# Square roots of the routing weights taken per expert tile, row writes in bursts of four, and new instruction orders

## The chip, the core and the metric

The kernel runs on one core of a Trainium2 chip. The core has five engines that the text speaks of: PE (matrix products and transposes), DVE (elementwise work and reductions), ACT (elementwise functions, rounding, some DMA issue), POOL (here: indirect DMAs that scatter and add rows), and SP (which only issues DMAs and reads a few numbers from a table). Each engine runs its own list of instructions in order; semaphores hold one engine back until another has come to a point. The metric is the device time of one execution in microseconds (us).

## The reference

4096 tokens (128 sequences of 32) of width 256 are first multiplied by a matrix of their sequence's condition. The result goes through a mixture of experts and is added to the input.

```python
wsel = jnp.take_along_axis(scores, topi, axis=1)            # 8 experts of 32, from 2 groups of 4
wsel = wsel / wsel.sum(-1, keepdims=True) * ROUTED_SCALE    # 2.5
cw = zeros((T, E)).at[arange(T)[:, None], topi].add(wsel)
x_lat = x @ fc1_w.T                                         # 256 -> 128
h = relu2(einsum('tl,eil->eti', x_lat, w1))                 # relu, squared
h = h * cw.T[:, :, None]
y_lat = einsum('eti,eli->tl', h, w2)
routed = y_lat @ fc2_w.T
shared = relu2(x @ shared_up_w.T) @ shared_down_w.T
```

`scores` is the sigmoid of the gate's product; a token's groups are the two with the largest sum of their two best biased scores.

## The kernel before

Every float32 product is done as three PE products of rounded parts: hi by hi, hi by lo, lo by hi. A value is rounded on ACT (hi), and DVE takes the difference (lo, the functions named `rest`).

**Stage 1** takes the tokens in eight blocks of 512: `project`, `gate_and_latent`, then the shared part in 16 units of 1024 columns, `shared_up(u)` and `shared_down(u)` on PE, with `relu_shared` and `square_shared` on ACT (`act_hi`, `act_full`) and `rest(u)` on DVE (`act_lo`). Routing runs beside it in five batches of 2, 2, 2, 1 and 1 blocks (`k` is the batch): DVE finds groups and experts (`group_scores`, `pick_groups`, `largest`, `mark`) and the weights (`combine_weights`), PE counts places (`rank(k)`), DVE turns them into row numbers (`slot_of_token`). A token goes to two groups, so POOL's `scatter(k)` writes each token's row twice: 32 tiles of 128 tokens by 2, 64 indirect DMAs of 128 rows to `rows_dram`. A row has 164 floats: 128 of the latent, and for each of four groups eight scales and the token's id (`payload`). `scatter(k)` waits for the scales (`s_ready`), the row numbers and the latent of its batch. The scales are square roots of the weights, since relu(h) times a root is squared afterwards; `roots(k)` takes them on DVE for a whole batch, by a start value from the bits and three Newton steps, ahead of `s_ready`.

When all ranks are counted, DVE's `tile_table` makes a table of where each expert tile lies. SP reads it word by word, writes four blocks of pad rows (L449), and waits for the pads and for all row writes before it loads the first tile's scales and ids (`load_sid(0)`, L409).

**Stage 2** has 19 expert tiles of up to 512 rows, each with the eight experts of one group in four units of two (`experts_up(i, u)` L735, `experts_down(i, u)` L756). For each tile: `load_sid` and `load_rows` (SP), `transpose_s` (PE, L709), `copy_s` and `store_s` (ACT, to `s_dram`), `load_scale` (SP, L442, each scale broadcast to all partitions), `relu_and_scale` (DVE, L1320), the two squares (ACT, L913 and L915), `rest` (DVE, L1052), the products, fc2, and an indirect add into the output on POOL (L565). The lists of all engines are written out by hand; at the change of stage the last shared units and the first tile's steps are interleaved.

The weights of a group are split into hi and lo on the chip in stage 1 and stored by `store_split` on SP; `splits_stored` waits for them.

Of the kernel before, what the change touches and what calls it, by code (L numbers as in the profile page):

```python
# [12 lines left out]
P = 128  # L13
# [25 lines left out]
SCORES_RING = 4  # L39

# [26 lines left out]
INVERSE_ROOT = float(0x5f3759df)  # L67
ROOT_STEPS = 3
WARM_UP = 80
DMA = 16  # L70
# [25 lines left out]
def adaln_ffn(nc, x, cond, cond_w, gate_b, ids, pad_rows, region, table_consts, up_w, down_w, rest_w, experts_raw, out):  # L96
# [11 lines left out]
    with ExitStack() as ctx:  # L108
# [40 lines left out]
        zero = sb("zero", [P, 1])  # L149
        table_load = sb("table_load", [P, 1])  # L150
# [4 lines left out]
        def w_slot(i, u):  # L155
# [4 lines left out]
            else:  # L160
# [6 lines left out]
        cw, clamped, root, squared = (s_t[:, n // 2, (n % 2) * NB * EXPERTS:(n % 2 + 1) * NB * EXPERTS]  # L167
                                      .rearrange("q (n e) -> q n e", e=EXPERTS) for n in range(4))
# [58 lines left out]
        rows_scattered = sem("rows_scattered")  # L227
# [34 lines left out]
        s_t_copied = sem("s_t_copied")  # L262
        y_hi_ready = sem("y_hi_ready")
# [9 lines left out]
        cw_ready = sem("cw_ready")  # L273
# [31 lines left out]

        def scatters(k):

            return FIRST_TILE[k + 1] * TOP_GROUPS * DMA

        @block.sync  # L310
        def _(sp):
# [142 lines left out]
            store_shared(5)  # L454
            sp.wait_ge(table_ready, 1)
            read_table(0)
            read_group(0)
# [3 lines left out]
            store_split(3)  # L461
            sp.wait_ge(pads_stored, GROUPS * DMA)
            sp.wait_ge(dummy_stored, DMA)
            sp.wait_ge(rows_scattered, scatters(BATCHES - 1))
            load_sid(0)
            load_rows(0)
            read_table(1)
            load_sid(1)
            load_rows(1)
            store_shared(6)  # L470
            for u in range(PAIRS):
                load_scale(0, u)
            read_group(1)
# [3 lines left out]
            for i in range(2, 4):  # L477
                read_table(i)
                load_sid(i)
# [26 lines left out]
        def _(pool):  # L506
# [4 lines left out]
            pool.wait_ge(const_step, 4)  # L511
# [22 lines left out]
            def scatter(k):  # L534
# [35 lines left out]
        def _(pe):  # L570
# [217 lines left out]
            gate_and_latent(2)  # L788
            shared_up(2)
            gate_and_latent(3)  # L790
            shared_up(3)
            project(4)
            shared_down(2)
            project(5)
            shared_down(3)
            rank(1)
# [6 lines left out]
            shared_up(6)  # L803
            shared_down(5)
# [3 lines left out]
            rank(2)  # L808
# [6 lines left out]
            shared_down(8)  # L815
            shared_up(10)
            shared_down(9)
            shared_up(11)
            rank(4)
            count_all()  # L820
# [35 lines left out]
        def _(act):  # L856
# [14 lines left out]
            def latent_and_scores(b):  # L871
# [3 lines left out]
                if b >= SCORES_RING:  # L875

                    act.wait_ge(cw_ready, BATCH_OF[b - SCORES_RING] + 1)
# [45 lines left out]

            def copy_s(i):
# [40 lines left out]
            latent_and_scores(2)  # L965
            relu_shared(2)
            square_shared(2)
            latent_and_scores(3)
# [3 lines left out]
            round_projection(5)  # L972
            latent_and_scores(4)
            round_weights(1)
# [8 lines left out]
            latent_and_scores(6)  # L983
            relu_shared(7)
            round_projection(7)
            square_shared(7)
            latent_and_scores(7)
            round_weights(2)
# [484 lines left out]
```

## Time and profile before

| | us |
|---|---|
| median of three executions | 441.94 |
| lowest, highest | 438.12, 442.09 |
| the profiled execution's own time | 439.32 |
| its span, first to last instruction | 437.5 |

| engine | busy us | share of the span |
|---|---|---|
| PE | 389.4 | 89% |
| DVE | 307.2 | 70% |
| ACT | 253.5 | 58% |
| POOL | 195.7 | 45% |

A share is a mean over two stages and the seam between them, so the rows below are read by stretch. A row of a timeline gives its start, its length, engine, line, operation, what is written and read, and in brackets how long the engine had been idle before it and what ended that.

### The profile page before, as it was taken

To read this page: it belongs to the slowest core of one execution; us is meant where nothing else is said; L and a number is where in the kernel's file an instruction comes from. 1 tells how busy PE (TensorE), PEld (TensorE's weight loads), DVE (VectorE), ACT (ScalarE), POOL (GpSimd) and SP (SyncE) were. 2 spreads that over 40 slices of the span, in tenths; PEclk is the share of its full clock that TensorE was granted. 3 is DMA by queue.
4 is the path that set the end of the run, shared out by engine and by line. 5 is a ranking of instruction groups with operands and counts; after the bars stand their busy time and mean duration, and the time that the engine had idled before them with its cause. 6 is when DMAs were issued, how large, how long until landed. Compare 5 with 4: busy or idle time off the path is not lost. (4 is left out here: it accounts for less than half of the span.)

```text
span 437.5 us, 7018 instructions
## 1 busy us (share of the span) xinstructions
PE 389.4 (89%) x2261; PEld 338.9 (77%) x2261; DVE 307.2 (70%) x581; ACT 253.5 (58%) x330; POOL 195.7 (45%) x153
## 2 busy tenths in 40 slices
PE   8797998999989929799999999999999999999720
PEld 8787988999979818588888888888878888888610
DVE  0247897999998823587877877877878778777400
ACT  1363261734654521677787777787776877877410
POOL 5000056767776700005335654536544556335562
PEclk9998999999999988899999999999999999999955
DMA  6991191663662688778999998999999989996432
GB/s 173 252 301 58 61 358 63 226 219 102 221 243 99 183 269 254 234 244 226 290 290 280 282 278 228 218 223 300 353 353 248 211 200 291 362 288 130 63 39 33
DMA packets 66825, 95.65 MB, mean 219 GB/s; under 512 B 19359, under 2 KB 48150, under 8 KB 66198
## 3 DMA queue, kind: packets, MB, share of 16 engines
q1 hardware_dynamic: 52786, 79.81, 56.0%
q0 software_dynamic: 13296, 15.08, 20.2%
q8 instruction: 18, 0.29, 0.3%
q10 hardware_dynamic: 708, 0.32, 0.3%
q14 instruction: 17, 0.14, 0.1%
HBM read 94.48 MB, written 30.18 MB: 285 GB/s over the span
## 5 line engine op out<-in xcount | busy, mean ns | idle before, releaser
L565 POOL DMA_INDIRECT out_x<-res,sid_sb x70 | 120.1, 1715 | 159.3 <-DMA out_x<-res,sid_sb 72.4
L1052 DVE TENSOR_TENSOR act_lo<-act_full,act_hi 128x1024 fp32r<-128x1024 f32 (+3 forms) x92 | 105.7, 1149 | 22.5 <-ACT act_full L915 18.4
L1320 DVE SCALAR_TENSOR_TENSOR scaled<-h_banks,cond_bd 128x1024 f32<-128x1024 f32 (+3 forms) x76 | 86.4, 1137 | 38.1 <-PE h_banks L735 37.9
L544 POOL DMA_INDIRECT rows_dram<-payload,slot_idx x64 | 68.7, 1073 | 54.1 <-DVE payload L1193 30.6
L735 PE MATMUL h_banks<-xc_hi,w_ring 128*128 128x512 f32 (+1 forms) x272 | 87.1, 402 | 2.2 <-issue 0.6
L913 ACT ACTIVATE act_hi<-scaled 128x1024 fp32r<-128x1024 f32 (+3 forms) x76 | 75.0, 986 | 1.4 <-ACT s_t L928 0.7
L756 PE MATMUL y_banks<-act_hi,w_ring 128*128 128x512 f32 (+1 forms) x272 | 72.4, 389 | 3.5 <-ACT act_hi L913 3.5
L915 ACT ACTIVATE act_full<-scaled 128x1024 f32<-128x1024 f32 (+3 forms) x76 | 74.7, 983 | 0.0
L756 PEld LDWEIGHTS y_banks<-act_hi,w_ring 128*128 128x128 f32 x272 | 50.8, 191 | 14.6 <-ACT act_hi L913 3.6
L735 PEld LDWEIGHTS h_banks<-xc_hi,w_ring 128*128 128x128 f32 x272 | 46.1, 190 | 13.1 <-issue 4.5
L735 PE MATMUL h_banks<-xc_lo,w_ring 128*128 128x512 f32 (+1 forms) x136 | 52.7, 387 | 0.0
L949 ACT ACTIVATE res<-t_banks 128x512 f32<-128x512 f32 (+1 forms) x36 | 21.1, 586 | 49.1 <-PE t_banks L774 39.2
L683 PE MATMUL y_banks<-small_hi,act_hi 128*128 128x256 f32 x128 | 38.5, 301 | 6.6 <-DVE act_lo L1052 6.6
L756 PE MATMUL y_banks<-act_lo,w_ring 128*128 128x512 f32 (+1 forms) x136 | 41.5, 387 | 0.2 <-DVE act_lo L1052 0.2
L683 PE MATMUL y_banks<-small_hi,act_lo 128*128 128x256 f32 x128 | 37.5, 293 | 0.0
L683 PE MATMUL y_banks<-small_lo,act_hi 128*128 128x256 f32 x128 | 37.5, 293 | 0.0
L887 ACT ACTIVATE scaled<-h_banks 128x1024 f32<-128x1024 f32 x16 | 16.4, 1023 | 28.4 <-PE h_banks L665 28.1
L683 PEld LDWEIGHTS y_banks<-small_hi,act_hi 128*128 128x128 f32 x128 | 25.9, 203 | 8.0 <-issue 7.7
L756 PEld LDWEIGHTS y_banks<-act_lo,w_ring 128*128 128x128 f32 x136 | 25.4, 190 | 6.0 <-DVE act_lo L1052 0.9
L735 PEld LDWEIGHTS h_banks<-xc_lo,w_ring 128*128 128x128 f32 x136 | 25.7, 189 | 5.5
L683 PEld LDWEIGHTS y_banks<-small_hi,act_lo 128*128 128x128 f32 x128 | 26.0, 203 | 0.2
L683 PEld LDWEIGHTS y_banks<-small_lo,act_hi 128*128 128x128 f32 x128 | 25.9, 202 | 0.0
(180 smaller groups left out, 668.3 us busy)
## 6 DMA issues: line engine op xcount, KB each, us to landing
w_ring<-w_dram SPq DMA_DIRECT2D x68, 512.0 KB
cond_bd<-s_dram SPq DMA_DIRECT2D x64, 512.0 KB, 5.7
w_dram<-w_ring SPq DMA_DIRECT2D x8, 1024.0 KB, 7.2
x_in<-in_x SPq DMA_DIRECT2D x8, 512.0 KB, 6.5
res<-in_experts_raw SPq DMA_DIRECT2D x4, 1024.0 KB, 10.3
out_x<-x_in SPq DMA_DIRECT2D x8, 512.0 KB, 3.8
rows_sb<-rows_dram SPq DMA_DIRECT2D x16, 256.0 KB, 5.0
rows_dram<-in_pad_rows SPq DMA_DIRECT2D x5, 328.0 KB, 4.5
```

What stands on the lines that cost most here:

```text
L544: pool.indirect_dma_start(rows_dram, bass.IndirectOffsetOnAxis(ap=slot_idx[:, which, n:n + 1], axis=0), payload[:, n, :], None).then_inc(r ...
L565: pool.indirect_dma_start(out, bass.IndirectOffsetOnAxis(ap=sid_sb[:, i % SID_RING, j, GROUP_SIZE:PER_GROUP], axis=0), res[:, i % 2, j * H ...
L683: last = pe.matmul(y_banks[:, j * H:(j + 1) * H], v, w, start=slot == 0 and j % 2 == 0 and n == 0, stop=slot == 1 and j % 2 == 1 and n == ...
L735: last = pe.matmul(h_banks[:, s, m * BANK:m * BANK + SIZE[i]], w, v, start=n == 0, stop=n == 2)
L756: last = pe.matmul(y, w, v, start=u == 0 and n == 0 and m == 0, stop=u == PAIRS - 1 and n == 2 and m == 1)
L887: act.activation(scaled[:, u % 2, :], h_banks[:, slot_of["u", u], :], ACT.Relu).then_inc(relu_ready, 1)
L913: act.activation(pair(act_hi, i, u), pair(scaled, i, u), ACT.Square).then_inc(act_hi_ready, 1)
L915: act.activation(pair(act_full, i, u), pair(scaled, i, u), ACT.Square).then_inc(act_full_ready, 1)
L949: act.activation(res[:, i % 2, part * BANK:part * BANK + n], t_banks[:, 1, 0:n], ACT.Copy)\
L1052: dve.tensor_tensor(lo, full, hi.bitcast(f32), ALU.subtract).then_inc(act_lo_ready, 1)
L1320: dve.scalar_tensor_tensor(pair(scaled, i, u), h, 0.0, scale, ALU.max, ALU.mult).then_inc(scaled_ready, 1)
```

## The change

Six things are done at once:

- `roots(k)` is gone. `combine_weights(k)` writes the weights straight into `payload` and raises `s_ready`; it has one more small product (by 2.5).
- The roots are taken per expert tile, after `load_sid(i)`: `seed_root(i)` on ACT (a square root with a tiny bias) and `root_of_scales(i)` on DVE (one Newton step in four dependent instructions, in place). `transpose_s(i)` waits for that. ACT's square root needs its function table, so a 128x1 square root stands behind `square_shared(8)` to load it.
- Row writes come in bursts of two tiles, four writes, with two semaphores in turn; a burst waits for the burst before the last, so at most eight are under way. Before, only batches 0 and 1 waited once each, for the eight writes just issued and all ahead of them.
- SP reads the table for tile 0 first, waits for the pads and rows, and loads sid and rows of the first tiles before it issues weights, scales and the last `store_split`.
- PE's list: `gate_and_latent(3)`, `rank(1)`, `rank(2)`, `rank(4)` and `count_all` earlier; `transpose_s(0)` ahead of `shared_up(15)`; `transpose_s(1)` ahead of `shared_down(15)`.
- ACT's and DVE's lists follow; `tile_table` stands right behind `rest(10)` instead of behind `rest(12)`.

```diff
@@ scatter (POOL)
-                    if n == FIRST_TILE[k] + BT and k < 2:
-                        pool.wait_ge(rows_scattered, TOP_GROUPS * n * DMA)
+                    burst = n // BURST
+                    if n % BURST == 0 and burst >= 2:
+                        pool.wait_ge(rows_scattered[burst % 2], burst // 2 * BURST * TOP_GROUPS * DMA)
...
-                            payload[:, n, :], None).then_inc(rows_scattered, DMA)
+                            payload[:, n, :], None).then_inc(rows_scattered[burst % 2], DMA)
@@ transpose_s (PE)
-                pe.wait_ge(sid_loaded[i % SID_RING], (i // SID_RING + 1) * DMA)
+                pe.wait_ge(roots_ready, i + 1)
@@ PE's list, its end
             shared_down(13)
+            transpose_s(0)
             shared_up(15)
-            transpose_s(0)
-            shared_down(SHARED_UNITS - 2)
             transpose_x(0)
-            shared_down(SHARED_UNITS - 1)
+            shared_down(14)
+            transpose_s(1)
+            shared_down(15)
             experts_up(0, 0)
-            transpose_s(1)
+            transpose_s(2)
             experts_up(0, 1)
-            transpose_s(2)
@@ new on ACT
+            def seed_root(i):
+                if i == 0:
+                    act.wait_ge(const_step, 5)
+                else:
+                    act.wait_ge(roots_ready, i)
+                act.wait_ge(sid_loaded[i % SID_RING], (i // SID_RING + 1) * DMA)
+                act.activation(root_seed[:, 0:ROWS_OF[i], :],
+                               sid_sb[:, i % SID_RING, 0:ROWS_OF[i], 0:GROUP_SIZE].bitcast(f32),
+                               ACT.Sqrt, bias=tiny[:, :]).then_inc(seed_ready, 1)
@@ the tile loop on ACT
                 if i + 3 < X_TILES:
                     store_s(i + 3)
+                if i + 4 < X_TILES:
+                    seed_root(i + 4)
@@ new on DVE (roots(k), 12 instructions a batch, is removed)
+            def root_of_scales(i):
...
+                dve.reciprocal(inverse, seed).then_inc(root_step, 1)
...
+                dve.tensor_tensor(guess, scales, inverse, ALU.mult).then_inc(root_step, 1)
...
+                dve.scalar_tensor_tensor(inverse, guess, -0.5, inverse, ALU.mult, ALU.mult).then_inc(root_step, 1)
...
+                dve.scalar_tensor_tensor(scales, inverse, 1.5, guess, ALU.add, ALU.mult).then_inc(roots_ready, 1)
@@ DVE's list, its end
             rest(10)
...
+            tile_table()
             rest(11)
...
             rest(13)
-            rest_of_weights(3)
+            root_of_scales(0)
             add_shared(6)
             rest(14)
+            root_of_scales(1)
+            root_of_scales(2)
+            rest_of_x(0)
             rest(15)
```

SP's list where the first expert tile's loads stand, before: tile 0's scales and ids (`sid_sb`) come behind weights and the last split (`w_dram<-w_ring`); two table reads (TENSOR_LOAD) go ahead of each later tile's load.

```order
L423 DMA w_ring<-w_dram 128x1024
L370 DMA w_dram<-w_ring 512x1x512 [waits w_lo,w_hi] x2
L409 ISA [waits rows_scattered,dummy_stored,pads_stored]
L409 DMA sid_sb<-rows_dram 128x4x9
L402 REGISTER_ALU
L402 DMA rows_sb<-rows_dram 128x4x128
L393 TENSOR_LOAD table
```

The same place of SP's list after the change.

```order
L447 DMA rows_dram<-in_pad_rows 16x5248
L391 TENSOR_LOAD table [waits table_ready]
L391 ISA x2
L392 TENSOR_LOAD table
L392 ISA x2
L407 ISA [waits rows_scattered0,rows_scattered1,dummy_stored,pads_stored]
L407 DMA sid_sb<-rows_dram 128x4x9
L400 REGISTER_ALU
L400 DMA rows_sb<-rows_dram 128x4x128
L391 TENSOR_LOAD table
```

The first load stands directly behind the pads and the first table read; weights, splits and scales moved behind the loads of four tiles.

ACT's list at the end of the shared part, before: the last relu (L887) and squares (L893, L896), then the copies of the transposed scales (L928) with their stores (L935), the rounding of x (L922), and the first expert's square (L913).

```order
L887 ACTIVATE scaled<-h_banks 128x1024 [waits act_full_ready,up_ready]
L893 ACTIVATE act_hi<-scaled 128x1024 [waits down_done,relu_ready]
L896 ACTIVATE act_full<-scaled 128x1024 [waits act_lo_ready]
L928 ACTIVATE s_t<-t_banks 36x128 [waits s_transposed]
L935 DMA s_dram<-s_t 4x9x128 [waits s_t_copied]
L922 ACTIVATE xc_hi<-t_banks 128x512 [waits x_transposed]
L928 ACTIVATE s_t<-t_banks 36x128 [waits s_transposed]
L935 DMA s_dram<-s_t 4x9x128 [waits s_t_copied]
L928 ACTIVATE s_t<-t_banks 36x128 [waits s_stored0,s_transposed]
L935 DMA s_dram<-s_t 4x9x128 [waits s_t_copied]
L913 ACTIVATE act_hi<-scaled 128x1024 [waits down_done,scaled_ready]
```

The same place after the change, from the squares of unit 14 on (relu L885, squares L891 and L894, seeds L928, copies L936, stores L943).

```order
L894 ACTIVATE act_full<-scaled 128x1024 [waits act_lo_ready]
L936 ACTIVATE s_t<-t_banks 36x128 [waits s_transposed]
L943 DMA s_dram<-s_t 4x9x128 [waits s_t_copied]
L928 ACTIVATE root_seed<-sid_sb,tiny 128x32 [waits sid_loaded1,roots_ready]
L928 ACTIVATE root_seed<-sid_sb,tiny 128x32 [waits sid_loaded2,roots_ready]
L885 ACTIVATE scaled<-h_banks 128x1024 [waits act_full_ready,up_ready]
L920 ACTIVATE xc_hi<-t_banks 128x512 [waits x_transposed]
L891 ACTIVATE act_hi<-scaled 128x1024 [waits down_done,relu_ready]
L894 ACTIVATE act_full<-scaled 128x1024 [waits act_lo_ready]
L936 ACTIVATE s_t<-t_banks 36x128 [waits s_transposed]
L943 DMA s_dram<-s_t 4x9x128 [waits s_t_copied]
L936 ACTIVATE s_t<-t_banks 36x128 [waits s_stored0,s_transposed]
```

The seeds of tiles 1 and 2 stand ahead of the last relu, and the copies of their scales behind the last squares.

## Rows read from the trace of the kernel before

**Rows 1.** Windows by stage: us, busy (instructions) of each engine, PEclk, DMA share, GB/s.

```profile
150.00:190.00 40.00, 28.96 (x149) 23.51 (x148) 18.42 (x17) 15.89 (x21) 2.21 (x2) 0.87 0.79 246
...
190.00:410.00 220.00, 217.88 (x1116) 182.60 (x1115) 173.92 (x174) 166.42 (x225) 108.25 (x63) 1.00 0.95 260
```

**Rows 2.** PE timeline at the change of stage: start, us, engine, line [wait ended by].

```profile
155.01 0.39 PE L665 MATMUL h_banks<-xc_lo,small_hi 128*128 128x512 f32 x1
...
163.77 0.40 PE L709 MATMUL t_banks<-ident,sid_sb 128*36 128x128 f32 x1 [8.37 <-DMA sid_sb<-rows_dram]
...
171.58 0.63 PE L735 MATMUL h_banks<-xc_hi,w_ring 128*128 128x512 f32 x2
...
176.47 0.29 PE L709 MATMUL t_banks<-ident,sid_sb 128*36 128x128 f32 x1 [1.85 <-DMA sid_sb<-rows_dram]
...
181.16 0.74 PE L756 MATMUL y_banks<-act_lo,w_ring 128*128 128x512 f32 x2 [0.18 <-DVE act_lo L1052]
```

**Rows 3.** POOL: first and last row write (timeline), all 64 (costliest groups).

```profile
58.11 1.10 POOL L544 DMA_INDIRECT rows_dram<-payload,slot_idx  x1 [28.33 <-DVE payload L1193]
...
150.55 1.96 POOL L544 DMA_INDIRECT rows_dram<-payload,slot_idx  x1 [0.30 <-issue]
...
L544 POOL DMA_INDIRECT rows_dram<-payload,slot_idx x64 | 68.7, 1073 | 54.1 <-DVE payload L1193 30.6 <-issue 18.0 <-DMA rows_dram<-payload,slot_idx 4.5
```

**Rows 4.** DVE timeline: routing of the first batch, later unit 10 and tile table.

```profile
48.21 0.42 DVE L1167 SCALAR_TENSOR_TENSOR s_t<-rows_sb,total 128x256 f32<-128x256 f32 x1
...
56.74 0.43 DVE L1193 TENSOR_TENSOR payload<-s_t 128x256 f32<-128x256 f32 x1
...
130.14 1.21 DVE L1052 TENSOR_TENSOR act_lo<-act_full,act_hi 128x1024 fp32r<-128x1024 f32 x1
...
142.74 0.14 DVE L1228 COPY counts<-t_banks 1x4 f32<-1x4 f32 x1
```

**Rows 5.** ACT timeline: a table load, two shared relus, a gap in a tile.

```profile
0.76 1.28 ACT L862 ACT_TABLE_LOAD   x1 [0.76 <-PEq L1463]
...
90.62 1.03 ACT L887 ACTIVATE scaled<-h_banks 128x1024 f32<-128x1024 f32 x1 [3.43 <-PE h_banks L665]
...
117.80 1.03 ACT L887 ACTIVATE scaled<-h_banks 128x1024 f32<-128x1024 f32 x1 [3.69 <-PE h_banks L665]
...
204.75 0.60 ACT L949 ACTIVATE res<-t_banks 128x512 f32<-128x512 f32 x1 [1.28 <-PE t_banks L774]
```

**Rows 6.** SP's queue, timeline: issues around the first tile, a later load.

```profile
144.18 5.67 SPq L449 DMA_DIRECT2D rows_dram<-in_pad_rows  x4
...
157.20 1.15 SPq L409 DMA_DIRECT2D sid_sb<-rows_dram  x1
...
173.94 2.49 SPq L409 DMA_DIRECT2D sid_sb<-rows_dram  x2
...
196.28 0.59 SPq L409 DMA_DIRECT2D sid_sb<-rows_dram  x1
```

**Rows 7.** Source view, issue to landing: scales and ids (L409), broadcast scales (L442).

```profile
DMA to landing us min/median/max: 2.2/4.2/8.2
...
DMA to landing us min/median/max: 2.8/5.7/9.1
```

**Rows 8.** PE timeline: a shared down product after an idle stretch.

```profile
36.68 0.36 PE L683 MATMUL y_banks<-small_hi,act_hi 128*128 128x256 f32 x1 [2.98 <-DVE act_lo L1052]
...
37.47 0.42 PE L683 MATMUL y_banks<-small_hi,act_hi 128*128 128x256 f32 x1
...
40.67 0.37 PE L683 MATMUL y_banks<-small_hi,act_hi 128*128 128x256 f32 x1
```

**Rows 9.** DVE timeline: the first expert tile, and a later one.

```profile
173.17 1.23 DVE L1320 SCALAR_TENSOR_TENSOR scaled<-h_banks,cond_bd 128x1024 f32<-128x1024 f32 x1 [0.16 <-PE h_banks L735]
...
179.88 1.22 DVE L1052 TENSOR_TENSOR act_lo<-act_full,act_hi 128x1024 fp32r<-128x1024 f32 x1 [4.00 <-ACT act_full L915]
...
206.14 1.23 DVE L1320 SCALAR_TENSOR_TENSOR scaled<-h_banks,cond_bd 128x1024 f32<-128x1024 f32 x1 [1.10 <-PE h_banks L735]
```

More of the change, by code:

```diff
@@ L39 @@
 SCORES_RING = 4
+BURST = 2
 SLOTS = TOKENS * TOP_GROUPS
@@ L149, in adaln_ffn @@
         zero = sb("zero", [P, 1])
+        tiny = sb("tiny", [P, 1])
+        root_seed, seed_inverse, root_first = (
+            sb(n, [P, BT, GROUP_SIZE]) for n in ("root_seed", "seed_inverse", "root_first"))
         table_load = sb("table_load", [P, 1])
@@ L452, in splits_stored @@
                     sp.wait_ge(w_stored[slot][w], GROUPS // 2 * DMA)
-            store_shared(5)
             sp.wait_ge(table_ready, 1)
             read_table(0)
+            sp.wait_ge(pads_stored, GROUPS * DMA)
+            sp.wait_ge(dummy_stored, DMA)
+            for parity in range(2):
+                sp.wait_ge(rows_scattered[parity], TILES // 2 * TOP_GROUPS * DMA)
+            load_sid(0)
+            load_rows(0)
+            for i in range(1, 4):
+                read_table(i)
+                load_sid(i)
+            load_rows(1)
+            store_shared(5)
             read_group(0)
@@ L460, in _ @@
                 load_weights(0, u)
[L461 to L470, printed above, removed]
             for u in range(PAIRS):
                 load_scale(0, u)
+            store_split(3)
+            store_shared(6)
             read_group(1)
@@ L983, in _ @@
             latent_and_scores(6)
+            round_weights(2)
             relu_shared(7)
+            square_shared(7)
             round_projection(7)
-            square_shared(7)
             latent_and_scores(7)
-            round_weights(2)
             relu_shared(8)
             square_shared(8)
+            act.wait_ge(table_loaded, 1)
+            act.activation(table_load[:, :], zero[:, :], ACT.Sqrt).then_inc(table_loaded, 1)
             relu_shared(9)
             square_shared(9)
-            round_weights(3)
             relu_shared(10)
             square_shared(10)
+            round_weights(3)
             relu_shared(11)
             square_shared(11)
-            for u in range(12, SHARED_UNITS):
-                relu_shared(u)
-                square_shared(u)
+            relu_shared(12)
+            square_shared(12)
+            relu_shared(13)
+            square_shared(13)
+            seed_root(0)
+            relu_shared(14)
+            square_shared(14)
             copy_s(0)
             store_s(0)
+            seed_root(1)
+            seed_root(2)
+            relu_shared(15)
             round_x(0)
-            for i in range(1, 3):
-                copy_s(i)
-                store_s(i)
+            square_shared(15)
+            copy_s(1)
+            store_s(1)
+            copy_s(2)
+            store_s(2)
             square(0, 0)
+            seed_root(3)
             for i in range(X_TILES):
@@ new lines, in root_of_scales @@
+            def root_of_scales(i):
+                scales = sid_sb[:, i % SID_RING, 0:ROWS_OF[i], 0:GROUP_SIZE].bitcast(f32)
+                seed, inverse, guess = (t[:, 0:ROWS_OF[i], :] for t in (root_seed, seed_inverse, root_first))
+                dve.wait_ge(seed_ready, i + 1)
+                dve.wait_ge(sid_loaded[i % SID_RING], (i // SID_RING + 1) * DMA)
+                if i > 0:
+                    dve.wait_ge(roots_ready, i)
+                dve.reciprocal(inverse, seed).then_inc(root_step, 1)
+                dve.wait_ge(root_step, 3 * i + 1)
+                dve.tensor_tensor(guess, scales, inverse, ALU.mult).then_inc(root_step, 1)
+                dve.wait_ge(root_step, 3 * i + 2)
+                dve.scalar_tensor_tensor(inverse, guess, -0.5, inverse, ALU.mult, ALU.mult).then_inc(root_step, 1)
+                dve.wait_ge(root_step, 3 * i + 3)
+                dve.scalar_tensor_tensor(scales, inverse, 1.5, guess, ALU.add, ALU.mult).then_inc(roots_ready, 1)
@@ L1431, in _ @@
                     rest(unit_of(i + 1, 0))
+                if i + 4 < X_TILES:
+                    root_of_scales(i + 4)
             rest_of_y(X_TILES - 1)
```

120 lines of the change are left out of this document (46 added, 74 removed).

## The prediction

> **What bounds the kernel now.** I read the windows by stage first, then PE's timeline at the change of stage, then what PE waits for. From 190 to 410 us PE is busy 217.88 of 220 us at the full granted clock [rows 1]: the expert tiles run at PE's pace, and work on other engines costs nothing there as long as it stays in their gaps. Between 150 and 190 us PE is busy 28.96 of 40 us, at a granted clock of 0.87 [rows 1]. That hole of 11 us is where a new order can win. PE's timeline says what ends it: the last shared up product starts at 155.01, and then PE stands 8.37 us for the first tile's scales and ids (sid_sb), and 1.85 us more for the third tile's at 176.47 [rows 2]. So the end of the kernel hangs on when the rows are in DRAM. The list that puts them there is POOL's: 64 row writes from 58.11 to 150.55 + 1.96 = 152.51 us [rows 3]. Its first write waits 28.33 us for the payload of the first batch [rows 3], which DVE finishes at 56.74 + 0.43 = 57.17 [rows 4]. The rest is nearly bare issue: 68.7 us of work, 18.0 of issue gaps, and some 7.7 of waits that make up the 94.4 [rows 3].
>
> **The scatter's start.** The combine weights start at 48.21 [rows 4]; between them and the payload stand, in before, an add, a weight split and twelve links for the roots. They go. What is left is one 128x8 product by 2.5 (about 0.2 us, my estimate, far under the 0.43 of a 128x256 form) and the product itself, 0.43 [rows 4]: ready at 48.85, 8.3 us earlier. The first write came 0.94 us after its payload, so it starts at 49.8.
>
> **The scatter's length.** Issue and gaps stay: 68.7 + 18.0 = 86.7 us, 1.35 us a write [rows 3]. The list starts earlier, but the third batch's scores do not: POOL has done 32 writes at 49.8 + 32 x 1.35 = 93, while the up product ahead of that batch's ranks ends at 90.62 [rows 5], with ranks, slots and weights still to come. I take a wait of 3 us (bounds 0 and 6; in before all waits for DVE after the first one are 30.6 - 28.33 = 2.3 [rows 3]). The new waits: a burst of four writes now waits for the burst before the last, whose last write was issued 5 writes, 6.7 us, ahead. In before each of two waits was for the write issued just ahead, and the two took 4.5 us [rows 3], so such a write lands some 2.3 us after its issue: the new waits are worth 0, and up to 4 us if a few of them land as late as the slowest rows of [rows 7] (8.2). The list ends at 49.8 + 86.7 + 3 = 139.5 instead of 152.5, and has landed by 142.
>
> **The other condition for sid0.** The first load also waits for the pad rows. Their list starts when the tile table's first links are done: the table began at 142.74 [rows 4], and SP issued the four pads from 144.18 to 149.85 [rows 6], the last landing some 4 us later, 11 us behind the table's first link. The new list has the table right behind the rest of unit 10, which ended at 130.14 + 1.21 = 131.35 [rows 4]; so pads are in at 142.7, and SP issues sid0 at about 143 instead of 157.20 [rows 6].
>
> **The first roots.** sid0 lands 4.2 us later by the median, 6.6 as it did in before (157.20 to 163.77 [rows 2, 6]): 147.2 to 149.6. Seed: one small ACT step. Root: four dependent links of 128x32, no more than 4 x 0.43 = 1.7 us [rows 4], nearer half of that, since the form is an eighth as wide. Both stand in order behind unit 13, so they are done at 150 to 151.5. PE comes to transpose_s(0) just ahead of the last up product, which now ends at 155.4 as before (155.01 + 0.39): no wait is left. If sid0 came 3 us later still, PE would begin to feel it.
>
> **The next three tiles.** SP is in order: after sid0 and rows0 (1.2 us each by the first issue of [rows 6]) come three pairs of table reads with a load each. Two loads of 0.59 with one pair of reads between them are 2.49 us long [rows 6], so a pair and its load cost 2.49 - 0.59 = 1.9; sid1, sid2 and sid3 go out at 147.3, 149.2 and 151.1. sid2 is in by 155.3, before ACT needs to turn to relu(15).
>
> **From up(15) to the experts.** ACT: relu(15) and two squares at 1.03 [rows 5] and a half-wide x rounding, 3.6 us: 159.0. DVE's rest(15), 1.21 [rows 4]: 160.2. PE's last shared down product, 24 products at 0.13 (37.47 - 36.68 over six [rows 8]): 163.3, and up(0,0) follows, at 171.58 in before [rows 2]. relu(0,0) starts 1.6 us behind it (173.17 - 171.58 [rows 2, 9]) and ends at 166.1; copy_s(2) and its store, two small ACT steps, stand ahead of the squares and follow transpose_s(2), just behind up(0,0): ACT is free at about 166.3. The two squares end at 168.3, act_lo's link at 169.5. In before that link waited 4.00 us for ACT [rows 9], which stood at copy_s(2) behind the late third transpose; that wait goes too. PE's act_lo part starts at 169.5 instead of 181.16 [rows 2]: **11.7 us earlier**. From there the pitch is the old one, and all that follows moves alike.
>
> **What is given back.** PE still idles about 1.5 us before the last down product and as much before the first expert's. After an idle of 2.98 us the trace shows 16 products at the lower of the two clocks, 0.21 us apart ((40.67 - 37.47) / 15) where 0.13 is usual: 1.4 us [rows 8]. Bounds 0 and 2.8 (twice); I take 1.4. Net **10.3 us**.
>
> **Costs that lie under cover.** The second table load is 1.28 us [rows 5] and sits behind square_shared(8), where ACT idled 3.69 us for PE [rows 5]: 0; without the cover 1.3, and a gain of 9.0. The Trainium skill (ScalarE: Activation LUTs, What ACT_TABLE_LOAD costs) puts every switch to another set at about 2.66 us with its drain; by it the step still fits into 3.69, but without the cover the gain would be 7.6. Which of the two holds, no row of this kernel shows. In the steady tiles each new seed is one small ACT step and each root four DVE links, 0.9 us (bounds 0.4 and 1.7) a tile. DVE idles 1.10 us for PE before a relu [rows 9] and is busy 173.92 of 220 us, ACT 166.42 [rows 1]; 19 tiles' links add 17 us to DVE's 46 idle ones. Taken as 0. If the cover were gone, the links would cost 19 x 0.9 = 17 us.
>
> **A late store_split.** It now stands behind load_scale(0), and SP waits for it before weights, rows and scales of later tiles. 2 MB of scales and 2 MB of splits at 246 / 0.79 = 311 GB/s [rows 1] take 13.5 us: from 156 to about 170, and scale(1,0) goes out at 171, landing 2.8 to 5.7 us later [rows 7]: 174 to 177. It is wanted at about 175 by a relu two units ahead of its product, with some 3 us to spare: 0, and up to 2 us at the long end. The Trainium skill (DMA: Bandwidth & Descriptors, Where 436 GB/s comes from) puts the limit of one core's traffic with its DRAM at about 358 GB/s; by it the 4 MB would take 11.7 us, the long end would shrink to nothing, and rival B below would keep 0.16 instead of 0.18. The row's lower rate, of this very stretch, is the one I use.
>
> **Rivals.** (A) As above: 10.3 us gained, less if scatter waits or the split cost some: **0.62**. (B) The scatter or SP's chain eats half. For it: three ends meet near 143 (writes, pads, table reads), and each us of sid0 or sid2 beyond 3 of slack goes to PE one to one. Three bursts that land in 8.2 us, and a split 2 us late, give 6 back: 4 to 7 gained, 433 to 436.5: **0.18**. (C) The change doesn't reach its end: 14 burst waits of 1 us each, or a scatter bound by the later batches (the last batch's payload moves only with PE's units), leave sid0 within 3 us of 157: no change, within 1%: **0.10**. Against it: once it has started, POOL's list waits for DVE only 2.3 us in before. (D) Slower: the scales reach every tile late. seed_root(i+4) stands in ACT's in-order list; where its load has not landed, ACT stops, and PE behind it. The load goes out 7.2 us ahead of the gap in which the seed would stand (196.28 [rows 6], to 204.75 - 1.28 [rows 5]), and that gap is 1.28 us long, of which the seed takes some 0.3: a landing of 8.2, the slowest of [rows 7], just does. It decides once landings pass about 9 us on most of the 19 tiles: at 1 us each 19 lost, 8.7 net, about 448. No row shows such a landing: **0.07**. (E) Over 15 gained, if the clock never falls and the later batches come early: **0.03**.
>
> **Numbers.** The profiled execution took 439.32 us (span 437.5 and 1.82 around it): 429.0 by the sum. The other three gave 438.12, 441.94 and 442.09; the mean of all four is 440.4, and 10.3 less is 430.1. I forecast **430**. The likeliest case alone spans 425 to 433.5 (gain 15 to 7); B reaches 436.5 and the near end of C 437.5. About 1% (4.4 us) is what a measurement of this kernel can tell from no change. Faster by more: A, B's larger part, E, 0.81; within it 0.13; slower 0.06.
>
> **What would show it.** First row write near 49.8 and the last before 143; no long wait of a row write for rows_dram; sid0 issued near 143; PE's wait for sid_sb (8.37 + 1.85 us [rows 2]) gone and none for roots in its place; the first expert's act_lo part on PE near 169 to 171; the stretch of PE at full load as long as before. Wrong if ACT or DVE idles for sid_sb from tile to tile, if PE's share after the first tile falls under 99%, or if the last write ends after 147.

## The result, and the profile after

| | before | after |
|---|---|---|
| median of ten executions each, us | 439.72 | 433.31 |
| lowest, highest | 436.63, 443.89 | 430.86, 438.70 |
| profiled execution's span | 437.5 | 430.2 |

The ratio is 0.9853, with a 95% interval of 0.9807 to 0.9900: 6.4 us faster, 4.4 to 8.5. The profiled execution gained 7.3. The forecast was 430, a gain of 10.3. Line numbers of the changed kernel differ: POOL's row write is L543, sid's load L407, the scales' transpose L707, the expert products L733 and L754, the relu with scales L1335, the split's store L368, the broadcast load L440.

Windows by stage of the changed kernel, columns as in [rows 1]; the last row is one of the tiles alone.

```profile
150.00:190.00 40.00, 35.12 (x186) 29.07 (x184) 27.11 (x39) 23.52 (x33) 0.00 (x0) 0.96 0.83 269
190.00:410.00 220.00, 213.42 (x1102) 179.24 (x1102) 179.82 (x227) 164.71 (x235) 117.09 (x65) 1.00 0.95 254
205.00:400.00 195.00, 192.56 (x984) 161.36 (x982) 164.32 (x205) 149.84 (x210) 103.66 (x57) 1.00 0.97 264
```

The hole of 11 us [rows 1] has shrunk to 4.9 us (40 - 35.12). In the tiles PE is still full, 192.56 of 195 us (before 193.06 in the same window); the share from 190 to 410 is lower mainly because the products now run out earlier (from 400 to 410 PE is busy 5.97 us, before 9.83).

PE's timeline at the change of stage, to be held against [rows 2].

```profile
152.08 0.27 PE L707 MATMUL t_banks<-ident,sid_sb 128*36 128x128 f32 x1
160.70 0.55 PE L682 MATMUL y_banks<-small_hi,act_hi 128*128 128x256 f32 x1 [2.18 <-DVE act_lo L1073]
166.45 0.27 PE L707 MATMUL t_banks<-ident,sid_sb 128*36 128x128 f32 x1
171.29 0.74 PE L754 MATMUL y_banks<-act_lo,w_ring 128*128 128x512 f32 x2 [0.76 <-DVE act_lo L1073]
176.29 0.70 PE L733 MATMUL h_banks<-xc_hi,w_ring 128*128 128x512 f32 x2 [1.06 <-issue]
179.13 0.27 PE L707 MATMUL t_banks<-ident,sid_sb 128*36 128x128 f32 x1
192.80 0.27 PE L707 MATMUL t_banks<-ident,sid_sb 128*36 128x128 f32 x1
```

Both waits for sid_sb (8.37 and 1.85 us [rows 2]) are gone, and the first expert's act_lo part starts at 171.29 instead of 181.16: 9.9 us earlier. But transpose_s(3) to transpose_s(4), the last two rows, takes 13.67 us, where before took 12.47. The relu of tile 1's first unit and these two transposes, in the kernel before:

```profile
187.35 1.22 DVE L1320 SCALAR_TENSOR_TENSOR scaled<-h_banks,cond_bd 128x1024 f32<-128x1024 f32 x1 [0.63 <-PE h_banks L735]
...
188.53 0.27 PE L709 MATMUL t_banks<-ident,sid_sb 128*36 128x128 f32 x1
...
201.00 0.27 PE L709 MATMUL t_banks<-ident,sid_sb 128*36 128x128 f32 x1
```

The same relu of the changed kernel shows why: DVE stood idle 2.39 us ahead of it, though its h_banks were there some 1.8 us earlier. That is an estimate: their products start at 176.29, and in tile 0 the relu starts 1.6 us behind the start of its own (165.06, 166.65).

```profile
179.70 1.23 DVE L1335 SCALAR_TENSOR_TENSOR scaled<-h_banks,cond_bd 128x1024 f32<-128x1024 f32 x1 [2.39 <-issue]
```

SP's queue, timeline, and the landing of the split stores between 150 and 190 us (source view).

```profile
132.82 5.06 SPq L447 DMA_DIRECT2D rows_dram<-in_pad_rows  x4
...
144.12 0.67 SPq L407 DMA_DIRECT2D sid_sb<-rows_dram  x1
...
156.39 1.77 SPq L440 DMA_DIRECT2D cond_bd<-s_dram  x4
158.27 1.61 SPq L368 DMA_DIRECT2D w_dram<-w_ring  x2
159.93 1.34 SPq L361 DMA_DIRECT2D out_x<-x_in  x1
170.69 1.16 SPq L421 DMA_DIRECT2D w_ring<-w_dram  x4
...
174.04 1.90 SPq L440 DMA_DIRECT2D cond_bd<-s_dram  x3
```

```profile
DMA to landing us min/median/max: 11.3/11.3/11.3
```

SP issues no transfer between 161.3 and 170.7. What its list waits for there is the split it issued at 158.27, which takes 11.3 us behind the broadcast scales of tile 0. Only then come tile 1's scales, at 174.04, and the relu that needs them at 179.70. The trace does not name the releaser of that relu ([2.39 <-issue]); e3, e5 and e12 below test it.

POOL's row writes, timeline: the first, those that waited for a burst over 1 us, and the last.

```profile
48.61 1.04 POOL L543 DMA_INDIRECT rows_dram<-payload,slot_idx  x1 [19.53 <-DVE payload L1191]
...
62.73 0.96 POOL L543 DMA_INDIRECT rows_dram<-payload,slot_idx  x1 [2.97 <-DMA rows_dram<-payload,slot_idx]
...
86.03 0.97 POOL L543 DMA_INDIRECT rows_dram<-payload,slot_idx  x1 [2.03 <-DMA rows_dram<-payload,slot_idx]
...
120.89 0.97 POOL L543 DMA_INDIRECT rows_dram<-payload,slot_idx  x1 [2.37 <-DMA rows_dram<-payload,slot_idx]
...
141.44 0.97 POOL L543 DMA_INDIRECT rows_dram<-payload,slot_idx  x1 [0.30 <-issue]
```

The list starts 9.5 us earlier than in [rows 3] and ends at 142.41, 10.1 us earlier.

### The profile page after: what moved, and what is told of

It reads as the page before. It is cut to its first block and busy times, and to the rows that moved or that the text cites. A ratio compares the mean times of both kernels' runs of the same rounds, so it can differ in the third digit from the quotient of the medians.

```text
span 430.2 us, 7101 instructions
## 1 busy us (share of the span) xinstructions
PE 388.1 (90%) x2261; PEld 338.1 (79%) x2261; DVE 303.2 (70%) x602; ACT 258.9 (60%) x351; POOL 200.1 (47%) x154
## 5 line engine op out<-in xcount | busy, mean ns | idle before, releaser
L564 POOL DMA_INDIRECT out_x<-res,sid_sb x70 | 124.9, 1785 | 157.3 <-DMA out_x<-res,sid_sb 72.1
L1335 DVE SCALAR_TENSOR_TENSOR scaled<-h_banks,cond_bd 128x1024 f32<-128x1024 f32 (+3 forms) x76 | 86.4, 1137 | 25.7 <-PE h_banks L733 23.2
L733 PE MATMUL h_banks<-xc_hi,w_ring 128*128 128x512 f32 (+1 forms) x272 | 86.7, 401 | 3.5 <-issue 1.5
L543 POOL DMA_INDIRECT rows_dram<-payload,slot_idx x64 | 68.2, 1065 | 45.2 <-DVE payload L1191 19.8
L754 PE MATMUL y_banks<-act_hi,w_ring 128*128 128x512 f32 (+1 forms) x272 | 71.2, 384 | 3.9 <-ACT act_hi L911 3.9
L913 ACT ACTIVATE act_full<-scaled 128x1024 f32<-128x1024 f32 (+3 forms) x76 | 74.7, 983 | 0.0
L754 PEld LDWEIGHTS y_banks<-act_hi,w_ring 128*128 128x128 f32 x272 | 50.2, 188 | 14.3 <-ACT act_hi L911 4.0
L733 PEld LDWEIGHTS h_banks<-xc_hi,w_ring 128*128 128x128 f32 x272 | 45.9, 189 | 14.7 <-issue 5.8
L733 PE MATMUL h_banks<-xc_lo,w_ring 128*128 128x512 f32 (+1 forms) x136 | 52.4, 385 | 0.0
L754 PE MATMUL y_banks<-act_lo,w_ring 128*128 128x512 f32 (+1 forms) x136 | 41.6, 388 | 1.4 <-DVE act_lo L1073 1.4
L885 ACT ACTIVATE scaled<-h_banks 128x1024 f32<-128x1024 f32 x16 | 16.3, 1022 | 26.3 <-PE h_banks L664 26.0
L754 PEld LDWEIGHTS y_banks<-act_lo,w_ring 128*128 128x128 f32 x136 | 25.2, 190 | 7.4 <-DVE act_lo L1073 2.5
L733 PEld LDWEIGHTS h_banks<-xc_lo,w_ring 128*128 128x128 f32 x136 | 25.6, 188 | 5.5
```

The source lines that it names most:

```text
L543: pool.indirect_dma_start(rows_dram, bass.IndirectOffsetOnAxis(ap=slot_idx[:, which, n:n + 1], axis=0), payload[:, n, :], None).then_inc(r ...
L564: pool.indirect_dma_start(out, bass.IndirectOffsetOnAxis(ap=sid_sb[:, i % SID_RING, j, GROUP_SIZE:PER_GROUP], axis=0), res[:, i % 2, j * H ...
L733: last = pe.matmul(h_banks[:, s, m * BANK:m * BANK + SIZE[i]], w, v, start=n == 0, stop=n == 2)
L754: last = pe.matmul(y, w, v, start=u == 0 and n == 0 and m == 0, stop=u == PAIRS - 1 and n == 2 and m == 1)
L885: act.activation(scaled[:, u % 2, :], h_banks[:, slot_of["u", u], :], ACT.Relu).then_inc(relu_ready, 1)
L913: act.activation(pair(act_full, i, u), pair(scaled, i, u), ACT.Square).then_inc(act_full_ready, 1)
```

## The experiments

Where a kernel isn't named, the edit is made in the changed one. "sid0 issued" is the start of SP's load of the first tile's scales and ids; "tile 1" is the start of the relu of tile 1's first unit; "3 to 4" is transpose_s(3) to transpose_s(4). All times in us; these three columns are read from one profiled execution each. The ratio is to the kernel before, timed on the same chip; the chips differ between groups of runs, so kernels are compared by it.

| kernel | median | ratio (95%) | sid0 issued | tile 1 | 3 to 4 |
|---|---|---|---|---|---|
| changed | 433.31 | 0.985 (0.981 to 0.990) | 144.12 | 179.70 | 13.67 |
| e1 no burst waits | 438.16 | 0.994 (0.991 to 0.998) | 148.15 | 184.77 | 19.37 |
| e2 roots back, dead | 444.91 | 1.012 (1.005 to 1.018) | 154.32 | 190.90 | 14.90 |
| e3 split ahead of scales | 430.62 | 0.976 (0.970 to 0.982) | 145.27 | 177.68 | 12.49 |
| e4 SP order of before | 445.85 | 1.012 (1.006 to 1.018) | 150.86 | 193.99 | 12.53 |
| e5 scales of tile 1 first | 431.41 | 0.980 (0.976 to 0.984) | 142.81 | 175.25 | 12.53 |
| e6 e1 and e5 | 432.66 | 0.984 (0.978 to 0.990) | 148.84 | 180.98 | 12.51 |
| e7 no roots after tile 3 | 433.43 | 0.986 (0.981 to 0.991) | 144.03 | 179.70 | 17.94 |
| e8 PE's end of before | 434.69 | 0.989 (0.983 to 0.995) | 143.14 | 181.57 | 12.52 |
| e9 before, new SP order | 445.60 | 1.014 (1.009 to 1.019) | 152.74 | 189.72 | 20.66 |
| e10 before, bursts | 440.38 | 1.001 (0.996 to 1.005) | 157.61 | 187.58 | 12.48 |
| e11 e9, split early | 437.87 | 0.996 (0.991 to 1.000) | 155.41 | 187.14 | 12.47 |
| e12 split issued by ACT | 430.24 | 0.977 (0.971 to 0.983) | 146.21 | 180.00 | 12.48 |

**e1: are the burst waits on the path?**

```diff
-                    if n % BURST == 0 and burst >= 2:
-                        pool.wait_ge(rows_scattered[burst % 2], burst // 2 * BURST * TOP_GROUPS * DMA)
+                    if n == FIRST_TILE[k] + BT and k < 2:
+                        for parity in range(2):
+                            pool.wait_ge(rows_scattered[parity], n // 2 * TOP_GROUPS * DMA)
```

> The changed kernel, with the waits of bursts taken out and the two waits of before put back (batches 0 and 1 wait once, for all writes ahead). Theory (the row writes are no longer on the path): three burst waits of 2.97, 2.03 and 2.37 us go, two others come back, so the last write ends some 3 us earlier than 142.4 and sid0 goes out near 141, but transpose_s(0) stays at about 152 and the time at 433 within 1.5 us. Rival (the scatter still sets the seam): each us of sid0 comes back, time 428 to 430.

Both were wrong: it is slower, 0.994. POOL's first wait for rows grew to 7.62 us, since the ninth write had to see all eight ahead of it land, not the first four only; SP had issued a split at 51.03 and raw weights at 52.45. The last write ended at 146.5, and sid0 went out 4 us later, not 3 earlier.

```profile
66.06 1.49 POOL L543 DMA_INDIRECT rows_dram<-payload,slot_idx  x1 [7.62 <-DMA rows_dram<-payload,slot_idx]
```

At transpose_s(0) that cost PE a wait of 1.2 us, and in tile 1 a second and longer one (PE's timeline):

```profile
152.11 0.29 PE L707 MATMUL t_banks<-ident,sid_sb 128*36 128x128 f32 x1 [1.18 <-DVE sid_sb L1209]
...
187.18 1.22 PE L754 MATMUL y_banks<-act_lo,w_ring 128*128 128x512 f32 x2 [4.18 <-DVE act_lo L1073]
```

That suggests a second chain that starts with sid0: sid0, scales of tile 0, split, its landing, scales of tile 1. e5 and e6 test it.

**e5: the scales of tile 1 ahead of the wait for the split.**

```diff
             store_split(3)
             store_shared(6)
+            load_scale(1, 0)
+            load_scale(1, 1)
             read_group(1)
             splits_stored(1)
...
-                        load_scale(i + 1, u)
+                        if i > 0 or u > 1:
+                            load_scale(i + 1, u)
```

> The changed kernel; on SP two of the four broadcast loads of tile 1's scales go ahead of the wait for the split (splits_stored(1)), nothing else. Theory (the split's landing holds SP until 170.7, and that wait makes tile 1's first relu late by 2.4 us): the idle goes, transpose_s(3) to transpose_s(4) takes about 12.5 instead of 13.7 us, relu(0,0) stays at 166.7, time 430 to 432. Rival (DVE's own links make tile 1 late): the pitch stays at 13.7 and the time at 433.

As expected: the scales go out at 165.19 instead of 174.04, the relu waits only for PE, and 3 to 4 is 12.53.

```profile
165.19 1.81 SPq L440 DMA_DIRECT2D cond_bd<-s_dram  x2
```

```profile
175.25 1.22 DVE L1338 SCALAR_TENSOR_TENSOR scaled<-h_banks,cond_bd 128x1024 f32<-128x1024 f32 x1 [0.63 <-PE h_banks L736]
```

**e6: the same edit on e1.**

> The same edit on the kernel without burst waits (438.2 us). Theory (what that kernel lost is SP's late chain: sid0 4 us later, so the split 4 us later, so tile 1's scales 4 us later): most comes back, 432 to 434, with sid0 still near 148 and PE's wait of 4.2 us for act_lo in tile 1 gone. Rival (crowded row writes cost something else, in the tiles too): still 436 or more.

432.66 against 438.16 (0.978 to 0.990 against 0.991 to 0.998): with sid0 as late as in e1 (148.84), the wait in tile 1 is gone, though PE still waits 1.07 us at transpose_s(0). Most of what e1 lost went through the split. The rival falls.

**e3 and e12: other places for the split.** e3 stores it on SP ahead of read_group(0); in e12 ACT issues the two stores behind seed_root(0), and SP's store_split(3) is left out.

```diff
 # e3, SP
             load_rows(1)
+            store_split(3)
             store_shared(5)
...
-            store_split(3)
             store_shared(6)
 # e12, ACT
             seed_root(0)
+            for w in range(2):
+                act.wait_ge(w_lo, 2 * 3 + w + 1)
+                act.wait_ge(w_hi, 2 * 3 + w + 1)
+                act.dma_start(w_dram[SPLIT_ORDER[3], :, :, w], w_ring[:, 1, :, w].bitcast(f32)).then_inc(w_stored[1][w], DMA)
```

> The changed kernel with store_split(3) on SP moved from behind load_scale(0) to ahead of read_group(0). Theory (SP stood from 159.9 to 170.7 for the split, so the broadcast scales of tile 1 came 2.4 us late): that idle of DVE at relu(1,0) goes, the pitch from transpose_s(3) to transpose_s(4) falls from 13.7 to about 12.5, time 1 to 2 us lower, 431 to 432. Rival (the split's 2 MB now delay load_scale(0)): relu(0,0) later than 166.65 by 2 to 4 us, time 434 to 437.

> The changed kernel, the split's two stores issued by ACT right behind seed_root(0), where ACT idled 1.43 us for PE, instead of by SP behind the scales. Theory: issued near 148, landed near 156, so neither tile 0's scales (which came 1.7 us late with the split just ahead of them) nor SP's later list wait; relu(0,0) at 166.7 or earlier, transpose_s(3) to (4) 12.5 us; time 429 to 431. Rival (the split's 2 MB delay the scales of tiles 1 and 2, wanted by seeds at 154.0 and 155.6): transpose_s(1) later than 158.3 by over 1 us, 431 to 434.

e3 gained what was expected in tile 1 (12.49) and paid part of the rival's price in tile 0: the relu stood 1.92 us for tile 0's scales, and up(0,2) waited for that late relu:

```profile
167.74 0.70 PE L733 MATMUL h_banks<-xc_hi,w_ring 128*128 128x512 f32 x2 [1.68 <-DVE scaled L1335]
```

e12 has neither wait, but its third sid load came later (transpose_s(1) waited 0.45 us), and its first relu came at 168.69, not by 166.7, behind products at the lower clock (see the last section). The three versions, 430.2 to 431.4, are faster than the kernel before. Their medians are 1.9 to 3.1 us below the changed kernel's too, but the interval of each overlaps its own (0.981 to 0.990), so that gain is likely and shown by none of them alone; their order is open. e5 is the smallest edit.

**e2 and e4: one part undone.** e2 puts eleven DVE links a batch, of the old roots' forms, back ahead of the payload; their result is unused. e4 gives SP its old list.

```diff
 # e2, in combine_weights, ahead of the payload (clamped, root, squared are scratch)
+                step(dve.tensor_scalar(clamped[:, 0:NT[k], :], work[:, 0:NT[k], :], TINY, None, ALU.max))
...
+                for _ in range(3):
+                    step(dve.tensor_tensor(squared[:, 0:NT[k], :], root[:, 0:NT[k], :], root[:, 0:NT[k], :], ALU.mult))
...
 # e4, SP
+            store_shared(5)
             sp.wait_ge(table_ready, 1)
             read_table(0)
+            read_group(0)
...
+            store_split(3)
             sp.wait_ge(pads_stored, GROUPS * DMA)
```

> The changed kernel with eleven dead DVE links a batch ahead of the payload, the same forms and sizes as the roots of before (their result is not used). It takes back the earlier start of the scatter and DVE's relief, and leaves all orders. Theory (the seam's gain comes from the earlier end of the scatter, with about 3 us of slack at transpose_s(0)): first write near 53.5, last near 147.5, sid0 near 149.5, PE waits 3 to 6 us at transpose_s(0); time 436 to 440. Rival (the new orders give the gain): time stays at 433 within 1.5 us.

> The changed kernel with SP's list around the first tile as in before: weights and the last split ahead of the wait for the scatter, table reads and loads of tiles 2 and 3 behind load_scale(0). Theory: sid0 goes out near 146 to 148 and lands behind the split, 152 to 154, sid2 and sid3 come 15 us later than now, near 167; PE waits for roots at transpose_s(0) and transpose_s(2), 6 to 9 us in all, time 438 to 442: most of the gain gone. Rival (only the scatter's end counts): sid0 and time as now, 433 within 1.5 us.

e2 lost 11.6 us, not 3 to 6, and not where the theory put it: transpose_s(0) waited for nothing, but came at 163.47 instead of 152.08. With the links back, PE does less in stage 1 (the windows from 50 to 150 us of e2 and of the changed kernel):

```profile
50.00:150.00 100.00, 90.38 (x589) 83.43 (x589) 84.03 (x309) 46.27 (x54) 66.89 (x63) 0.93 0.56 188
```

```profile
50.00:150.00 100.00, 96.21 (x669) 88.69 (x670) 73.45 (x270) 52.52 (x62) 67.08 (x63) 1.00 0.59 197
```

PE is busy 5.8 us less there, on 589 products instead of 669 and at a granted clock of 0.93 instead of 1.00. So the new order of routing rests on the DVE time that the roots left. How e2's loss divides between idle PE, the lower clock and the later scatter (its last write ended at 151.25) stays open.

e4 lost more than expected (445.85, not 438 to 442) and is slower than the kernel before. PE waits 11.4 us, not 6 to 9: at transpose_s(0) and, since ACT stands in order at seed_root(2), whose scales SP loads only at 168.94, at transpose_s(1), not at transpose_s(2) (PE's waits, us in all, times, longest).

```profile
PE t_banks L709 <- DVE xc_lo L1341: 6.6, 1, 6.6
PE t_banks L709 <- DVE sid_sb L1211: 4.8, 1, 4.8
```

**e9, e10, e11: one part alone, in the kernel before.** e9 has only the new SP list, e10 only the new burst waits, e11 is e9 with the split ahead of read_group(0).

> The kernel before, with nothing but SP's list around the first tile as in the changed kernel (pads and rows awaited first, loads of tiles 0 to 3, then weights, scales, the last split). Theory (half of the seam's loss is the split ahead of sid0 in SP's queue): the last row write stays at 152.5, sid0 goes out near 155 instead of 157.2 and lands in 3 to 4 us instead of 6.6, PE's wait of 8.4 us falls to 3 to 5 and the one of 1.85 goes; 3 to 6 us faster than before, ratio 0.986 to 0.993. Rival (the order pays only with the earlier scatter): within 1 us of before.

> The kernel before, with nothing but the new burst waits of the row writes. Theory (a burst waits only while the split's and raw weights' transfers crowd the rows, 53 to 65, 82 to 92 and 113 to 123 us; before's own two waits of 1.64 and 2.90 us are of the same kind): waits of 2 to 8 us in all instead of 4.5, last write within 3 us of 152.5, time within 1% of before. Rival (the bursts alone give the gain): ratio 0.985.

> The kernel before with the new SP order of the last run but one (1.014 of before), and the split moved ahead of read_group(0), behind the loads of tiles 0 to 3. Theory (that order gained 7.7 us at the seam, 173.4 against 181.2 for the first expert's act_lo part, and lost 10.8 by the late split: scales of tile 1 came after 189 and skipped weight loads held PE 2.3 and 3.2 us): PE's wait of 6.1 us for act_lo and those for w_ring fall to 2 us or less in all, time 433 to 436, ratio 0.983 to 0.991. Rival (the order alone costs, wherever the split stands): 1.00 or more.

e10: no difference; three burst waits of 4.3 us in all, the last write issued at 151.4. e9 is the most telling miss: it did at the seam what the theory said, and was slower (PE's timeline; here L754 and L707 as above).

```profile
155.18 0.29 PE L707 MATMUL t_banks<-ident,sid_sb 128*36 128x128 f32 x1 [1.21 <-DMA sid_sb<-rows_dram]
...
173.43 0.74 PE L754 MATMUL y_banks<-act_lo,w_ring 128*128 128x512 f32 x2 [0.75 <-DVE act_lo L1050]
...
192.12 1.22 PE L754 MATMUL y_banks<-act_lo,w_ring 128*128 128x512 f32 x2 [6.11 <-DVE act_lo L1050]
...
204.13 0.27 PE L707 MATMUL t_banks<-ident,sid_sb 128*36 128x128 f32 x1
```

The act_lo part is 7.7 us earlier than in [rows 2], and transpose_s(4) is 3.1 us later than the 201.00 of before. Tile 1's relu stood 10.73 us: scales behind the split. PE also waited 2.25 and 3.24 us for weight loads (w_ring). These loads are conditional; a tile whose weights are already on the core skips the transfer, but PE still waits for the load's semaphore, which comes in SP's order (the first was issued at 163.57, and PE went on at 163.94). In e11 the split no longer holds tile 1 (12.47), but skipped weight loads and scales of tile 0 stand behind it, and the expected 4 to 7 us came to 1.8 with an interval that reaches 1.000. So neither of the two places tried is good while the scatter ends at 151 to 153.

```profile
169.26 1.19 PE L733 MATMUL h_banks<-xc_hi,w_ring 128*128 128x512 f32 x2 [4.90 <-DMA w_ring<-w_dram]
...
177.12 0.70 PE L733 MATMUL h_banks<-xc_hi,w_ring 128*128 128x512 f32 x2 [2.19 <-DVE scaled L1318]
```

**e7: what the roots cost in the tiles.** seed_root and root_of_scales are left out for tiles 4 to 18, so those tiles' hidden values are scaled by the weights, not their roots; their `transpose_s` waits for the load of sid again.

```diff
-                if i + 4 < X_TILES:
-                    seed_root(i + 4)
...
-                if i + 4 < X_TILES:
-                    root_of_scales(i + 4)
```

> The changed kernel with seed_root and root_of_scales left out for tiles 4 to 18, whose scales are then the plain weights; tiles 0 to 3 keep theirs. 15 tiles lose one ACT step and four DVE links, 0.3 and 0.9 us each. Theory (they lie in gaps): time within 1 us of 433. Rival (they cost PE some 0.1 us a tile, and explain the last us that the gain lost between tile 4 and the end): 431 to 432, and the distance from transpose_s(4) to the last transpose falls by over 1 us.

The time is the same. From transpose_s(4) to the last one (tile 18) it took 186.46 us (193.75 to 380.21), the changed kernel 186.94 (192.80 to 379.74), before 186.37 (201.00 to 387.37): 0.5 us for fifteen tiles, in one profiled execution each. The same run holds a second finding: its PE came to tile 1 three microseconds earlier (transpose_s(3) at 175.81, not 179.13), and the relu of tile 1 still started at 179.70.

```profile
179.70 1.22 DVE L1336 SCALAR_TENSOR_TENSOR scaled<-h_banks,cond_bd 128x1024 f32<-128x1024 f32 x1 [5.68 <-issue]
```

**e8: PE's order at the end of stage 1 as before.**

```diff
-            transpose_s(0)
             shared_up(15)
+            transpose_s(0)
+            shared_down(14)
             transpose_x(0)
-            shared_down(14)
-            transpose_s(1)
             shared_down(15)
             experts_up(0, 0)
-            transpose_s(2)
+            transpose_s(1)
             experts_up(0, 1)
+            transpose_s(2)
```

> The changed kernel with PE's list at the end of stage 1 as in before: transpose_s(0) behind the last up product, transpose_s(1) and (2) behind the first and second expert's. Theory (the root of tile 0 has time to spare there, so the place of the transposes is worth little once sid0 is early; the store of tile 0's scales comes 3 us later, and SP issues the broadcast loads that much later): 0 to 3 us slower, 433 to 436. Rival (the earlier transposes carry the gain): 438 or more.

1.4 us slower in the median, within what was expected, and the intervals overlap: with an early sid0 the place of the transposes is worth little. PE comes to tile 1 later here (transpose_s(3) at 182.74), so its relu at 181.57 waits only for PE (0.62 us), and the late split costs nothing (12.52).

## Why the prediction was right, and what it had wrong

**Scatter's start.** Forecast 49.8, came at 48.61. Right: the roots left the chain ahead of the payload.

**Scatter's length.** This step missed twice, in opposite ways, so that its end came close by luck. The wait for the third batch, taken as 3, did not come. The burst waits, taken as 0 with at most 4, were 8.0 in five waits, 7.4 of it in the three shown. The landing of some 2.3 us that was read from before's two waits is not that of every write: the first burst, whose last write was issued at 53.50, was not all in before 62.7. Each of the three long waits ends 10 to 12 us behind SP's issue of a split (52.46, 74.12, 109.69), with raw weights right behind it, and the DMA share is 1.05 from 56 to 64 us and 1.02 from 76 to 84. That this traffic holds the rows up is argued from these times; no run takes it away. The list ended at 142.41 instead of 139.5; sid0 went out at 144.12 instead of 143, but the four sid loads landed in 2.2 to 3.4 us, where 4.2 to 6.6 had been taken.

**The seam.** No wait for sid0 or its root at transpose_s(0), a down product behind 2.18 us of idle at the lower clock, and the act_lo part at 171.29 where the sum gave 169.5 + 1.4 = 170.9. Right, with the size.

**The late split** is the step that failed: a mechanism named, and its size set too low. It was taken as 0, up to 2 us at the long end: scales out at 171, in by 174 to 177, with 3 us to spare. They went out at 174.04, since weights, rows and a store of the output stand ahead of them behind the split, and the relu started at 179.70, 35.6 us after sid0. It keeps that distance in e7 (35.7) and nearly in e1, e2 (36.6 each) and e9 (37.0), wherever PE stands; with the scales or the split moved ahead (e5, e6, e3) the distance is 32.4, 32.1 and 32.4, and there the relu waits for PE. So in the changed kernel tile 1 hangs on sid0 by SP's list, not on PE: what PE gains at the seam beyond that is lost again, 1.2 us in the profiled execution and 5.4 in e7's. The slack of 3 us that the prediction saw for sid0 was true of transpose_s(0) alone (in e1 sid0 came 4.0 us later, and PE waited 1.2 there).

**Given back.** The lead was 9.9 us at the act_lo part, 9.4 at transpose_s(3), 8.2 at transpose_s(4), 7.6 at the last transpose, 7.3 at the end. "From there the pitch is the old one" is thus the other thing the sum had wrong: of the 10.3 us it gave, 9.9 came, and 2.6 were lost behind the seam, 1.2 of them to the split. The roots may be 0.5 of the rest (e7); what the remaining 0.9 is stays open. The 1.4 us taken for the lower clock is what this profiled execution paid at the last shared down product (5.75 against 4.33 us, last section); the profiles of e5 and e3 paid nothing and e12's 2.6, so that this term met is luck.

**Costs under cover.** Right: the table load (1.28) and its root lay in ACT's gap behind square_shared(8), and the roots in the tiles cost 0.5 us in all (e7's profile; its time shows no difference). ACT waited for a sid load three times in the tiles, 2.3 us in all, so rival D's wait did not come from tile to tile. PE's share of the tiles, 192.56 of 195 us or 98.7%, is just under the 99% that the prediction named as a sign of being wrong; before has 99.0% in that window.

**Rivals.** The likeliest case said 10.3 us; 6.4 came. The result, 433.3, lies 0.2 us inside the end of A's range (425 to 433.5) and at the near end of B's (433 to 436.5), and the gain lies in B's 4 to 7. Both of B's mechanisms were seen, three late bursts and a late split, but not at its price of 6 us: sid0 went out 1.1 us later than forecast, which cost PE nothing at transpose_s(0), and tile 1 lost 1.2. So the forecast held at its edge, and in part by B's mechanism, which the sum had at 0. That the change has a part which alone would do it was not shown: bursts alone give nothing (e10), SP's list alone loses (e9) or barely gains (e11), and without SP's list or with DVE's old load the rest is slower than before (e4, e2). The roots alone, in the kernel before, were not tried.

## What to carry to other kernels

When a stall at a seam is shortened, follow the whole in-order list of the engine that issues the transfers, up to the second tile: a wait that cost nothing before (here for a store of 2 MB, which the new list issues later) becomes the next bound. A limit on transfers under way can shorten a list when its wait is for older transfers: a wait for all of eight took 7.62 us where one for the older four took 2.97 (e1 and the changed kernel; in the kernel before the two kinds made no difference, e10). A new order can rest on time that another part of the same change freed, so parts are tried both alone and taken out.

## What the runs showed that was not expected

The same idle of 2.2 us ahead of the last shared down product was followed by the lower of TensorE's two clocks in the changed kernel's profile (granted clock 0.52 from 160.70 to 164.00) and by the full one in e5's and e3's (1.00). The first product's row tells it, 0.55 us in the changed kernel, 0.36 here in e5:

```profile
159.41 0.36 PE L685 MATMUL y_banks<-small_hi,act_hi 128*128 128x256 f32 x1 [2.19 <-DVE act_lo L1076]
```

From there to transpose_s(2) it took 5.75 us in the changed kernel's profile, 4.33 in e5's and 6.94 in e12's (161.55 to 168.49): 1.4 to 2.6 us more than e5's, with the same list on PE. So profiles of single executions can differ by that much in the seam, whatever the change.

The load of the square root's table took 1.28 us, with no idle time right before or behind it (ACT's timeline: the square ahead ended at 113.70 + 1.04 = 114.74):

```profile
114.77 1.28 ACT L1000 ACT_TABLE_LOAD   x1
116.06 0.20 ACT L1000 ACTIVATE table_load<-zero 128x1 f32<-128x1 f32 x1
```

The 2.66 us that the Trainium skill (ScalarE: Activation LUTs, What ACT_TABLE_LOAD costs) states for a switch with its drain would need 1.38 us more; in this row they are not there, and the measurement decides.
